# One of four Gram cells of the fifth search: read from the kept row on chip or gathered, in a fused convolution and matching-pursuit kernel

## The chip, the cores and the metric

One core of one Trainium2 chip runs the whole kernel. The metric is the device time of one execution in microseconds; the table below has the median of three runs and, beside it, the one profiled execution from which all rows come.

## What is computed

The input is 16 images of 64 channels, 128 by 128. Two layers follow each other, each on a group-normalised input and with a residual sum. Layer 0 is a circular 3x3 convolution. Layer 1 cuts the image into patches of 4x4 pixels (1024 values each, 1024 patches an image) and finds for each patch five atoms of a dictionary of 512 by orthogonal matching pursuit:

```python
G = D.T @ D + DIAG_EPS * eye(N);  h_bar = (D.T @ X).T;  h = h_bar
for k in range(1, K_MAX + 1):                  # K_MAX = 5
    index = argmax(abs(h * ~mask), axis=1)     # the next atom
    ...
    G_stack = G[I, index[:, None]]             # cells: this atom with each earlier one
    w = solve_triangular(L, G_stack, lower=True)
    ...                                        # L grows by a row
    x_stack = solve_triangular(L.T, y, lower=False)
    h = h_bar - einsum('bk,bkn->bn', x_stack, G[I])
return x + (D @ coeffs)                        # reshaped to the image
```

## The kernel before

An image is 1024 patches: eight tiles of 128 patches (a patch a partition), in two groups of four (T = 4). A unit of the pursuit is (image, group, k): the k-th search, k from 0 to 4, for the four tiles of one group. In the kernel's tables a unit stands as (back, group, k), where back says how many images it lies behind the image that is being convolved. HEAD (18 units), UNITS (10 units, the loop period, run 11 times) and TAIL (32 units) set the order of units; two groups are always under way, so that one searches while the other's data comes. UNITS is (1,0,0), (2,1,3), (1,0,1), (2,1,4), (1,0,2), (1,1,0), (1,0,3), (1,1,1), (1,0,4), (1,1,2).

The work of one unit, by engine:

- ScalarE (ACT) writes the scores |h| of a tile (L969). VectorE (DVE) takes the maximum of each tile (L1105, `MAX8`), finds its place (L1114, `FIND_INDEX8`), and writes the atom's number to `which` (L1117) and, for k > 0, the flat places of its Gram cells with the k earlier atoms to `cell` (L1123).
- GpSimd (POOL) waits for `cell` and gathers: `find_cells` (L778) issues one indirect DMA for each tile and each earlier atom, 4k in all, one number a partition each, into `v`; `find_rows` (L794) issues four, one a tile, for the atom's whole row of the Gram matrix (512 numbers) into `u`. k = 4 needs no rows. POOL also gathers the atoms' words for one tile a group (L817, `fetch`) and adds the results to HBM (L802).
- VectorE turns the cells into one more row of the Cholesky factor in small steps (`factor_row`, L1153 to L1185), each pair of L1153 and L1157 a step of forward substitution. For k < 4 this is `algebra`; for k = 4 it is `coefficients`, whose tiles carry the suffix `_last`, and which solves for the coefficients too. Then `project` (L1245, L1254) takes the earlier kept rows out of the new row in `u`, in place, and updates `h` with it. So a kept row holds the Gram row after forward substitution, and a number of it at the new atom's place is what `factor_row` would make of the gathered cell.
- The coefficients become 512-wide planes (`ce`, from one-hot tiles `hot`, L1002 and L1010) and weighted sums of words (`pk`, L1023). TensorE (PE) turns the planes (`turn`) and multiplies them with the dictionary (`recon`, L1321); it also convolves (`convolve`, L1391 to L1400) and correlates the patches with the atoms (`correlate`, L1335, from ACT's `z`, L900).

`HEAD_VECTOR_PLAN`, `VECTOR_PLAN`, `TAIL_VECTOR_PLAN` and their likes for ACT and POOL are tables that put such extra pieces at numbered places between the searches' own instructions; PE's order is written out by hand. ("al", g, k, n) stands for n small steps of the algebra.

In the last group of all (image 15, group 1), k = 2 to 4, the kernel already reads instead of gathering: `read_cells` (L1141) compares `count` (0 to 511 in each partition, f16) with the new atom's number, multiplies with the kept row and sums, one instruction a tile and earlier atom:

```python
dve.scalar_tensor_tensor(junk_sums[:, m % 2], count[:], which[:, img % CO_RING, g, k, t:t + 1],
                         kept(img, g, j, t), ALU.is_equal, ALU.mult,
                         accum_out=v[:, g, k - 1, j, t:t + 1])
```

## Time and profile before

| | |
|---|---|
| median of three runs | 3295.68 us (3295.4 to 3302.02) |
| profiled execution, its own time | 3296.47 us |
| its span | 3294.3 us |
| mean granted TensorE clock | 0.934 |
| PE, DVE, ACT, POOL busy | 87%, 79%, 54%, 63% of the span |
| indirect DMAs for cells, rows, words | 1256, 504, 160 |

The span falls into a head (0 to 514 us, 18 units), eleven loop periods (514 to 2597 us) and a tail. A period is taken from the first maximum of one search (1,0,0) to that of the next; the eleven are 187.7 to 193.6 us long. An indirect DMA counts as busy on POOL only while POOL makes it; between two of them the profile shows 0.30 us in which POOL waits for nothing ("issue").

### The profile page before, as it was taken

What the parts mean: (1) busy time and instruction counts of PE and PEld (TensorE: products, weight loads), DVE (VectorE), ACT (ScalarE), POOL (GpSimd) and SP (SyncE); (2) the same over time, 40 slices, a digit from 0 to 9 for tenths busy, and PEclk for the clock granted to TensorE, in tenths of its full rate; (3) what the DMA queues carried; (4) which work ended last, traced back from release to release, by engine and by line L of the source; (5) the groups of instructions that cost most, each with busy time, mean ns of one, the idle gap of its engine ahead of it and who ended that gap; (6) DMA issues with size and microseconds to landing.
All of it is one profiled execution on the core that took longest, in us unless ns stands there. A gap on an engine that the chain in (4) does not pass through costs nothing.

```text
span 3294.3 us, 34009 instructions
## 1 busy us (share of the span) xinstructions
PE 2872.8 (87%) x9552; PEld 1315.8 (40%) x9552; DVE 2594.3 (79%) x6666; ACT 1786.3 (54%) x2995; POOL 2091.0 (63%) x2005
## 2 busy tenths in 40 slices
PE   4998879899989899989999989999999998986456
PEld 1343334344434344444434444444434434443233
DVE  1246887887888788888978888888878988888884
ACT  4456554746556465646646564655646564454232
POOL 0035666667767776676766676776776667767752
PEclk9998989999999999999999999999999999998778
DMA  4434535545556454654656454555645463544344
GB/s 148 143 101 169 200 121 177 160 142 172 157 182 199 160 159 134 198 169 152 184 172 183 142 183 144 174 158 186 199 156 156 141 192 113 155 143 109 99 119 96
DMA packets 161948, 514.31 MB, mean 156 GB/s; under 512 B 58464, under 2 KB 58720, under 8 KB 144736
## 3 DMA queue, kind: packets, MB, share of 16 engines
q0 software_dynamic: 114048, 288.08, 32.1%
q1 hardware_dynamic: 47712, 224.06, 19.0%
q8 instruction: 77, 1.26, 0.2%
q14 instruction: 111, 0.91, 0.1%
HBM read 373.58 MB, written 138.41 MB: 155 GB/s over the span
## 4 chain that ended last, share of the span: by engine, by line
POOL 37%; DVE 22%; issue 15%; PE 12%; DMA 9%; ACT 3%; POOLq 0%; ACTq 0%; DVEq 0%
POOL v L778 31%; DVE u L1245 7%; DVE idx L1114 5%; DMA u<-marked_rows,which 4%; PE gen_ps L1321 4%; POOL u L794 4%; DVE top L1105 4%; DMA atom<-atom_rows,which 3%; PE conv_ps L1391 3%; DVE h L1254 3%; DMA v<-gram_rows,cell 2%; PE gen_ps L1335 2%; POOL atom L817 1%; PE conv_ps L1398 1%; PE gen_ps L1352 1%
## 5 line engine op out<-in xcount | busy, mean ns | idle before, releaser
L778 POOL DMA_INDIRECT v<-gram_rows,cell x1256 | 1336.0, 1064 | 688.6 <-issue 360.6
L1335 PE MATMUL gen_ps<-dn,z 128*128 128x512 f32 x2048 | 926.1, 611 | 62.5 <-ACT z L900 59.6
L969 ACT ACTIVATE score<-h 128x512 f32<-128x512 f32 x640 | 384.3, 605 | 928.8 <-DVE h L1254 589.5
L1321 PE MATMUL gen_ps<-ct,dt 128*128 128x384 f32 x2048 | 766.7, 524 | 69.0 <-ACT rb L888 29.1
L1391 PE MATMUL conv_ps<-xh,wc 128*128 128x512 f32 x1536 | 731.8, 628 | 90.2 <-ACT xa L922 74.1
L794 POOL DMA_INDIRECT u<-marked_rows,which x504 | 509.0, 1010 | 188.3 <-issue 152.9
L1335 PEld LDWEIGHTS gen_ps<-dn,z 128*128 128x128 f32 x2048 | 395.3, 196 | 568.4 <-issue 495.5
L1245 DVE SCALAR_TENSOR_TENSOR u<-u,nl 128x512 f32<-128x512 f32 x748 | 515.4, 746 | 75.0 <-DMA u<-marked_rows,which 73.6
L1321 PEld LDWEIGHTS gen_ps<-ct,dt 128*128 128x128 f32 x2048 | 397.5, 205 | 383.7 <-issue 162.6
L1105 DVE MAX8 top<-score 128x8 f32<-128x512 f32 x640 | 420.5, 688 | 109.9 <-ACT score L969 99.5
L1391 PEld LDWEIGHTS conv_ps<-xh,wc 128*128 128x128 f32 x1536 | 300.3, 201 | 466.0 <-issue 464.9
L1114 DVE FIND_INDEX8 idx<-h 128x8 uint32<-128x520 f32 x640 | 434.2, 692 | 0.0
L1254 DVE SCALAR_TENSOR_TENSOR h<-u,na,h 128x512 f32<-128x512 f32 x504 | 353.8, 744 | 8.9 <-DMA u<-marked_rows,which 8.6
L1400 PE MATMUL conv_ps<-xh,wq 64*64 64x512 f32 x1536 | 359.3, 597 | 0.0
L1398 PE MATMUL conv_ps<-xh,wq 64*64 64x512 f32 x1536 | 359.2, 597 | 0.0
L900 ACT ACTIVATE z<-xa,fac 128x512 f32<-128x512 f32 x256 | 293.0, 1254 | 58.1 <-PE gen_ps L1335 49.9
L888 ACT ACTIVATE rb<-gen_ps 128x512 f32<-128x512 f32 x256 | 268.8, 1105 | 89.9 <-PE gen_ps L1323 72.0
L1010 DVE SCALAR_TENSOR_TENSOR ce<-hot,xc,ce 128x512 f32<-128x512 f16 x384 | 276.6, 746 | 13.5 <-ACT ce L869 6.7
L922 ACT ACTIVATE xa<-conv_ps,shift 128x1024 f32<-128x1024 f32 x128 | 141.6, 1106 | 185.4 <-PE conv_ps L1400 185.3
L817 POOL DMA_INDIRECT atom<-atom_rows,which x160 | 168.3, 1052 | 57.9 <-issue 46.9
L1398 PEld LDWEIGHTS conv_ps<-xh,wq 64*64 64x64 f32 x1536 | 102.0, 131 | 238.5 <-issue 238.5
L1023 DVE SCALAR_TENSOR_TENSOR atom<-atom,xc 128x1024 f32<-128x1024 f32 x128 | 163.4, 1276 | 28.0 <-DMA atom<-atom_rows,which 23.0
(122 smaller groups left out, 2056.6 us busy)
## 6 DMA issues: line engine op xcount, KB each, us to landing
xh<-x_paired SPq DMA_DIRECT2D x128, 650.0 KB, 4.9
y_rows<-xa SPq DMA_DIRECT2D x64, 1024.0 KB, 9.1
y_rows<-rb POOLq DMA_DIRECT2D x64, 1024.0 KB
xs<-x_pairs SPq DMA_DIRECT2D x120, 512.0 KB
v<-gram_rows,cell POOLq DMA_INDIRECT x1256
u<-marked_rows,which POOLq DMA_INDIRECT x504, 4.2
xa<-x_pairs SPq DMA_DIRECT2D x4, 1024.0 KB, 8.0
atom<-atom_rows,which POOLq DMA_INDIRECT x160, 8.8
```

What stands on the lines that cost most here:

```text
L778: pool.indirect_dma_start(v[:, g, k - 1, j, t:t + 1], None, cells, bass.IndirectOffsetOnAxis(ap=cell[:, g, k // (KMAX - 1), j, t:t + 1], a ...
L794: pool.indirect_dma_start(kept(img, g, k, t), None, marked, bass.IndirectOffsetOnAxis(ap=which[:, img % CO_RING, g, k, t:t + 1], axis=0))\
L969: act.activation(score[t % 2][:], h[:, g * T + t, 0:ATOMS], ACT.Abs).then_inc(score_ready[g], 1)
L1105: dve.max(top8[:, t, :], score[t % 2][:]).then_inc(top_found[g], 1)
L1114: dve.max_index(idx8[:, t, :], h[:, g * T + t, ATOMS:HW], h[:, g * T + t, :]).then_inc(located[g], 1)
L1245: dve.scalar_tensor_tensor(kept(img, g, k, t), kept(img, g, j, t), nl[:, g, k - 1, j, t:t + 1], kept(img, g, k, t), ALU.mult, ALU.add).the ...
L1254: dve.scalar_tensor_tensor(hh, kept(img, g, k, t), na[:, img % 2, g, k, t:t + 1], hh, ALU.mult, ALU.add)\
L1321: pe.matmul(to[:, 0:TURNED * P], dt_[:, a, d, :], ct[:, g % CT_RING, a, :], start=(a == 0), stop=(a == NA - 1))
L1335: last = pe.matmul(to[:], z[:, t % 2, d // PATCH, d % PATCH, :], dn[:, d, :], start=(d == 0), stop=(d == ND - 1))
L1391: pe.matmul(conv_ps[:, a], wc[:, tap, a * CIN:a * CIN + P], rows[:, a + 1:a + 2 * CP:2, tap:tap + W], start=(tap == 0), stop=False)
L1398: pe.matmul(conv_ps[above, a], wq[second, tap, :], rows[second, a:a + 2 * CP - 1:2, tap:tap + W], start=False, stop=(tap == TAPS - 1))
L1400: last = pe.matmul(conv_ps[below, a], wq[first, tap, :], rows[first, a + 2:a + 2 * CP + 1:2, tap:tap + W], start=False, stop=(tap == TAPS ...
```

## The change

In the fifth search (k = 4) of each group but the last of all, three of the four cells a tile are gathered, those of the first three atoms. The fourth, of the newest and the fourth atom, is read by VectorE out of the kept row of the fourth atom, as the last group does it. The read number needs no forward substitution, so that the three others take two steps less a group. The read's wide result goes to a tile of its own, `junk` (f16). For other k the numbers of gathers stay (4k).

```diff
-CELLS = T * sum(range(KMAX - 1))
-FORWARD = [max(0, 2 * (k - 1)) for k in range(KMAX)]
+READ = {4: 1}
+GATHERED = [k - READ.get(k, 0) for k in range(KMAX)]
+CELLS = T * sum(GATHERED[:KMAX - 1])
+FORWARD = [max(0, 2 * (m - 1)) for m in GATHERED]
+CELL_STEPS = [k for k in range(1, KMAX) if GATHERED[k] > 0]
...
+        junk = sb("junk", [P, ATOMS], F16)
...
+        def gathered(img, g, k):
+            return 1 if last_pursuit(img, g, k) else GATHERED[k]
...
             def find_cells(img, g, k):
...
-                    for j in range(1 if read_in_place(img, g, k) else k):
+                    for j in range(gathered(img, g, k)):
...
             def read_cells(img, g, k):
                 dve.wait_ge(which_ready[g], at(img, KMAX, k + 1))
...
+                if last_pursuit(img, g, k):
...
+                else:
...
                     for t in range(T):
...
+                        m = (img * GROUPS + g) * T + t
+                        if m:
+                            dve.wait_ge(cell_read, m)
+                        dve.scalar_tensor_tensor(junk[:], count[:], which[:, img % CO_RING, g, k, t:t + 1],
+                                                 kept(img, g, k - 1, t), ALU.is_equal, ALU.mult,
+                                                 accum_out=v[:, g, k - 1, k - 1, t:t + 1]).then_inc(cell_read, 1)
                         yield
+                    dve.wait_ge(cell_read, (img * GROUPS + g + 1) * T)
...
             def factor_row(img, g, k, wait, step, n, tmp_, squares, total, pivot):
-                for j in range(0 if read_in_place(img, g, k) else k - 1):
+                m = gathered(img, g, k)
+                for j in range(m - 1):
...
             def coefficients(img, g):
...
-                if read_in_place(img, g, KMAX - 1):
+                if gathered(img, g, KMAX - 1) < KMAX - 1:
                     yield from read_cells(img, g, KMAX - 1)
...
+                dve.wait_ge(v_last[g], at(img, 16 * T * GATHERED[KMAX - 1], 16 * T * gathered(img, g, KMAX - 1)))
...
 VECTOR_PLAN = {
...
-    158: [(2, ("ce", 1, 0, 4)), (2, ("pk", 1, 2)), (1, ("al", 0, 4, 2)), (2, ("ce", 1, 1, 0)), (1, ("al", 0, 4, 1))],
+    155: [(1, ("al", 0, 4, 1))], 158: [(2, ("pk", 1, 1)), (2, ("ce", 1, 0, 2))],
+    159: [(1, ("al", 0, 4, 1)), (2, ("pk", 1, 2)), (1, ("al", 0, 4, 1))],
```

All plan tables and PE's order were fitted anew; HEAD, UNITS, TAIL and the loading of images are as they were. Three places show how the instructions moved. In the listings a row is a line of the kernel, an operation, the tiles it writes and reads, a shape and how often in a row.

VectorE in the loop, behind the search (1,0,4), in the search (1,1,2) that follows; first before, then the change (L1190 is the read, L1010 and L1042 a plane of `ce`, L1123 and L1156 the list of cells that POOL waits for):

```order
L1010 SCALAR_TENSOR_TENSOR ce<-hot,xc,ce 128x512 x2
L1105 MAX top<-score 128x8 x2
L1109 TENSOR_TENSOR h<-top,plus_minus 128x4x8
L1002 TENSOR_SCALAR hot<-count,which 128x512 x2
L1010 SCALAR_TENSOR_TENSOR ce<-hot,xc,ce 128x512 x2
L1114 MAX_INDEX idx<-h 128x8 x4
L1002 TENSOR_SCALAR hot<-count,which 128x512 x2
L1010 SCALAR_TENSOR_TENSOR ce<-hot,xc,ce 128x512 x2
L1117 TENSOR_TENSOR which<-idx 128x4
L1023 SCALAR_TENSOR_TENSOR atom<-atom,xc 128x1024
L1119 TENSOR_TENSOR pos<-idx 128x4
L1123 SCALAR_TENSOR_TENSOR cell<-which 128x8
```

```order
L1137 MAX top<-score 128x8
L1190 SCALAR_TENSOR_TENSOR junk,v<-count,which,u 128x512
L1137 MAX top<-score 128x8
L1034 TENSOR_SCALAR hot<-count,which 128x512 x2
L1042 SCALAR_TENSOR_TENSOR ce<-hot,xc,ce 128x512 x2
L1141 TENSOR_TENSOR h<-top,plus_minus 128x4x8
L1190 SCALAR_TENSOR_TENSOR junk,v<-count,which,u 128x512
L1146 MAX_INDEX idx<-h 128x8 x4
L1190 SCALAR_TENSOR_TENSOR junk,v<-count,which,u 128x512
L1149 TENSOR_TENSOR which<-idx 128x4
L1151 TENSOR_TENSOR pos<-idx 128x4
L1156 SCALAR_TENSOR_TENSOR cell<-which 128x8
```

Before, three planes and a sum of words stand ahead of the list of cells; now one plane and the reads do, and the other pieces stand behind it.

POOL in the loop, from the gathers of the search (1,0,3) to those of the next (2,1,3); before, then the change (`v` are cells, `u` rows, `atom` words, `y_rows` the addition to HBM):

```order
L778 DMA v<-gram_rows,cell 128x1 x12
L794 DMA u<-marked_rows,which 128x512 x4
L802 DMA y_rows<-rb 128x2048
L778 DMA v<-gram_rows,cell 128x1 x4
L817 DMA atom<-atom_rows,which 128x1024
L794 DMA u<-marked_rows,which 128x512 x4
L817 DMA atom<-atom_rows,which 128x1024 x2
L802 DMA y_rows<-rb 128x2048
L778 DMA v<-gram_rows,cell 128x1 x24
L794 DMA u<-marked_rows,which 128x512 x4
```

```order
L810 DMA v<-gram_rows,cell 128x1 x12
L826 DMA u<-marked_rows,which 128x512 x4
L834 DMA y_rows<-rb 128x2048
L810 DMA v<-gram_rows,cell 128x1 x4
L826 DMA u<-marked_rows,which 128x512 x4
L849 DMA atom<-atom_rows,which 128x1024 x3
L810 DMA v<-gram_rows,cell 128x1 x20
L826 DMA u<-marked_rows,which 128x512 x4
L849 DMA atom<-atom_rows,which 128x1024
L834 DMA y_rows<-rb 128x2048
```

The run of 24 cells (16 of the fifth search, 8 of the other group's third) is one of 20, and one addition to HBM has moved from ahead of it to behind the rows that follow it.

ACT in the loop, around the four scores of the search (2,1,4); before, then the change (L900 and L932 make `z`, an input of `correlate`):

```order
L922 ACTIVATE xa,sums<-conv_ps,shift 128x2x512
L969 ACTIVATE score<-h 128x512 x4
L900 ACTIVATE z<-xa,fac 128x128x4 x4
L910 ACTIVATE h<-gen_ps 128x512 x2
L869 ACTIVATE ce<-hot,xc 128x512
```

```order
L1001 ACTIVATE score<-h 128x512
L954 ACTIVATE xa,sums<-conv_ps,shift 128x2x512
L932 ACTIVATE z<-xa,fac 128x128x4 x2
L663 ACTIVATE few,minus_shift<-sums 128x4
L892 ACTIVATE ct<-ct_ps 128x4x128
L1001 ACTIVATE score<-h 128x512 x2
L663 ACTIVATE junk_sums,sums<-xa,minus_shift 128x1024 x2
L932 ACTIVATE z<-xa,fac 128x128x4 x2
L942 ACTIVATE h<-gen_ps 128x512 x2
```

The first of the two `z` tiles behind the four scores now stands between the second and the third of them.

## Rows read from the trace of the kernel before

**Rows 1.** The page: the busy line of part 1, the chain of part 4 by engine.

```profile
PE 2872.8 (87%) x9552; PEld 1315.8 (40%) x9552; DVE 2594.3 (79%) x6666; ACT 1786.3 (54%) x2995; POOL 2091.0 (63%) x2005
...
POOL 37%; DVE 22%; issue 15%; PE 12%; DMA 9%; ACT 3%; POOLq 0%; ACTq 0%; DVEq 0%
```

**Rows 2.** Two loop periods: start:end, length; busy PE, PEld, DVE, ACT, POOL; PEclk; DMA.

```profile
707.30:895.60 188.30, 173.96 (x591) 79.84 (x590) 159.48 (x414) 110.46 (x186) 132.68 (x127) 0.95 0.55 169
895.60:1084.90 189.30, 173.63 (x591) 79.41 (x590) 159.12 (x414) 110.88 (x186) 130.73 (x127) 0.95 0.55 168
```

**Rows 3.** The same view, the two stretches behind the two fifth searches of a period.

```profile
1059.66:1098.86 39.20, 39.20 (x122) 17.99 (x121) 30.78 (x89) 18.19 (x29) 30.20 (x29) 1.00 0.32 89
967.48:1004.17 36.69, 36.69 (x110) 16.48 (x112) 30.18 (x83) 29.59 (x52) 28.03 (x28) 0.94 0.26 81
```

**Rows 4.** Timeline of POOL (start, us): first and seventeenth gather of the two stretches.

```profile
967.92 1.05 POOL L778 DMA_INDIRECT v<-gram_rows,cell  x1 [6.51 <-DVE cell L1123]
...
989.51 0.94 POOL L778 DMA_INDIRECT v<-gram_rows,cell  x1 [0.30 <-issue]
...
1060.10 1.03 POOL L778 DMA_INDIRECT v<-gram_rows,cell  x1 [0.77 <-DVE cell L1123]
...
1082.90 0.94 POOL L778 DMA_INDIRECT v<-gram_rows,cell  x1 [0.31 <-issue]
```

**Rows 5.** Timeline of VectorE in the two stretches: the instructions that waited, releaser in brackets.

```profile
994.83 0.70 DVE L1105 MAX8 top<-score 128x8 f32<-128x512 f32 x1 [3.27 <-ACT score L969]
...
1001.41 0.19 DVE L1153 TENSOR_TENSOR tmp<-nl,v 128x4 f32<-128x4 f32 x1 [2.23 <-DMA v<-gram_rows,cell]
...
1059.66 0.17 DVE L1123 SCALAR_TENSOR_TENSOR cell<-which 128x16 uint32<-128x16 uint32 x1
...
1084.04 0.17 DVE L1153 TENSOR_TENSOR tmp_last<-nl,v 128x12 f32<-128x12 f32 x1 [2.27 <-DMA v<-gram_rows,cell]
...
1094.01 0.16 DVE L1153 TENSOR_TENSOR tmp<-nl,v 128x4 f32<-128x4 f32 x1 [1.91 <-DMA v<-gram_rows,cell]
...
1098.86 2.74 DVE L1245 SCALAR_TENSOR_TENSOR u<-u,nl 128x512 f32<-128x512 f32 x4 [2.86 <-DMA u<-marked_rows,which]
```

**Rows 6.** By tile and by form on VectorE: the existing reads, a substitution step of the solve.

```profile
L1141 DVE SCALAR_TENSOR_TENSOR junk_sums<-count,which,u x12: 737/742/751, 3157.5 to 3221.5; 128x512 bf16<-128x512 f16 x12
...
L1141 DVE DVE_READ_ACCUMULATOR junk_sums<-count,which,u x12: 74/78/82, 3158.2 to 3222.1; 128x1 f32 x12
...
L1153 DVE TENSOR_TENSOR tmp_last<-nl,v 128x4 f32<-128x4 f32 x31 | 4.8, 156 | 0.2
```

**Rows 7.** Timelines of ACT and PE around the search ahead of the first stretch.

```profile
955.64 1.26 ACT L969 ACTIVATE score<-h 128x512 f32<-128x512 f32 x2 [13.09 <-DVE h L1254]
...
963.41 4.36 ACT L900 ACTIVATE z<-xa,fac 128x512 f32<-128x512 f32 x4
...
965.74 14.78 PE L1335 MATMUL gen_ps<-dn,z 128*128 128x512 f32 x27 [9.05 <-ACT z L900]
```

**Rows 8.** Waits of VectorE behind the loop (2597 to 3294) and ahead of it (0 to 514).

```profile
DVE tmp_last L1153 <- DMA v<-gram_rows,cell: 28.6, 5, 7.3
...
DVE top L1105 <- ACT score L969: 35.4, 16, 6.8
...
DVE tmp_last L1153 <- DMA v<-gram_rows,cell: 9.4, 3, 4.7
```

**Rows 9.** Timelines of VectorE and POOL: planes, and gathers beside them and elsewhere.

```profile
979.38 1.41 DVE L1010 SCALAR_TENSOR_TENSOR ce<-hot,xc,ce 128x512 f32<-128x512 f16 x2
...
984.39 1.40 DVE L1010 SCALAR_TENSOR_TENSOR ce<-hot,xc,ce 128x512 f32<-128x512 f16 x2
...
980.07 1.54 POOL L778 DMA_INDIRECT v<-gram_rows,cell  x1 [0.30 <-issue]
...
984.41 0.95 POOL L778 DMA_INDIRECT v<-gram_rows,cell  x1 [0.30 <-issue]
...
1079.70 2.90 POOL L778 DMA_INDIRECT v<-gram_rows,cell  x1 [0.30 <-issue]
```

More of the change, by code:

```diff
@@ L1134, in read_cells @@
                 dve.wait_ge(which_ready[g], at(img, KMAX, k + 1))
[L1135 to L1144 removed]
+                if k > 1:
+                    dve.wait_ge(row_step[g], at(img, ROWS, T * sum(range(k))))
```

251 lines of the change are left out of this document (128 added, 123 removed), and 509 rows, old and new, of tables (BANKS, HEAD_SCALAR_PLAN, HEAD_VECTOR_PLAN, SCALAR_PLAN).

## The prediction

> **What bounds the kernel now.** I read the page first, then the loop by periods, then the two places in a period where a fifth search hands over to POOL, then the waits. The page [rows 1] shows no engine that is simply full: PE is busy 87% of the span, VectorE 79%, POOL 63%. The chain that ended last goes through POOL for 37% and through "issue" for 15%; most of that issue is the 0.30 us between two gathers of POOL [rows 4], so that about half of the chain is POOL making indirect DMAs. In a loop period of about 188.5 us [rows 2] the three engines have 174 (PE), 159 (VectorE) and 132 us (POOL, without its issue gaps) to do. What ends a period is a relay: VectorE searches, POOL gathers, VectorE waits for the landing, and so on; the reader is to see that VectorE has 29 us of idle time in a period although it is the engine that drives the relay, and PE 15 us.
>
> The change takes gathers out at two places of the period, the searches (2,1,4) and (1,0,4). Behind each POOL runs without a pause through 16 cells of the fifth search, 8 cells of the other group's third search and that search's rows, which VectorE needs to go on. From the first of the 16 to the seventeenth gather takes 989.51 - 967.92 = 21.6 us in one place and 1082.90 - 1060.10 = 22.8 us in the other [rows 4], so a gather with its gap costs 1.35 and 1.43 us there. The two stretches, from the list of cells to the first use of the other group's rows, are 36.7 and 39.2 us long, and VectorE is busy in 30.2 and 30.8 of them [rows 3]. What it waits for in the second is POOL three times, the cells of the fifth search (2.27 us), the other group's cells (1.91) and rows (2.86); in the first it waits 2.23 us for cells but also 3.27 us for a score of ACT, which is late because the correlation on PE is [rows 5]. PE is busy all through both stretches [rows 3].
>
> **The change, part by part.** *Gathers taken out.* There are 32 groups, and the last of all already reads, so 31 x 4 = 124 gathers go. At 1.35 to 1.43 us each that is 5.4 to 5.7 us a group on POOL, 171 us in all at most.
>
> *Reads added.* The same instruction stands at the end of the trace, with the same kinds of operands but a bf16 result: 742 ns, and 78 ns for reading out the accumulator [rows 6]. Four of them are 3.3 us a group. In return a pair of substitution steps goes; such a step is 156 ns busy [rows 6], two make 0.3. Net 3.0 us more of VectorE a group, 93 us in all. The reads wait only for the number of the new atom and for the kept row, both made by VectorE itself before, so they add no wait on another engine. The slot of the fourth kept row is shared by the two groups, but the other group's fourth row is fetched only after a search that stands behind the reads in VectorE's order.
>
> *What the refit moves.* Behind (1,0,4) the list of cells that POOL needs next used to stand behind three planes and a sum of words; now one plane and three reads are ahead of it, so the list is there when POOL's twelve gathers end and POOL does not stop between them. All in all the same planes and sums of words lie in the two stretches as before. POOL's addition to HBM moves behind the rows that VectorE waits for, and only the rows of a search without algebra come after it. One `z` tile moves ahead of the last two scores of (2,1,4), on ACT.
>
> *The second stretch.* VectorE needs 30.8 + 3.0 = 33.8 us for its work, against 39.2: 5.4 us can go. POOL's part shortens by 5.7. The smaller counts: 5.4 us.
>
> *The first stretch.* 30.2 + 3.0 = 33.2 against 36.7 gives 3.5 us, if the late score comes earlier too. If that wait of 3.27 us stays, only 0.2 us is left. I take the middle, 1.8. Together 7.2 us a period by VectorE and POOL.
>
> *What PE allows.* PE has 174 us of work in a period [rows 2] and full stretches on both sides, so it can follow only as far as its own idle time shrinks. The largest piece is one wait of 9.05 us for `z`; ACT had scored two tiles by 956.9 us and made `z` only from 963.41 on, behind the other two scores, which wait for VectorE [rows 7]. With one `z` between them, PE can start about 963.4 - 956.9 = 6.5 us sooner. That is a bit less than 7.2, so I take 6.5 us a period: 11 x 6.5 = 71.5 us.
>
> *Tail and head.* In the tail six groups change. VectorE waits there 28.6 us in five waits for the cells of a fifth search, 5.7 each [rows 8], more than the 3.0 of the added work. Half a period's 7.2, 3.6 us a group, gives 21.6. In the head three groups change; there the scores from ACT cost more (35.4 us) than these cells (9.4 in three waits) [rows 8], so a group gains between nothing and 3.6; I take 1.5, together 4.5.
>
> *A price of the port.* Most gathers take 0.94 or 0.95 us, some more: one took 1.54 us beside the plane that VectorE began at 979.38, another only 0.95 beside the plane begun at 984.39; the longest of the two stretches took 2.90 us [rows 9]. A plane has an f16 and an f32 input from on-chip memory, as the read has. So a read can lengthen the gather beside it by nothing to 0.6 us; at the second stretch's 5.7 against 5.4 POOL has 0.3 us to spare, and with half of the planes' rows showing no cost I take nothing in the sum, keeping the rest for a rival. The Trainium skill, "GPSIMD Engine Reference", section 1 (Specifications), has a rule that speaks against this change: POOL's access to on-chip memory is shared with VectorE and contends with VectorE instructions that have two inputs there. By that rule the 124 reads and the gathers beside them hold each other up; the trace agrees with it at the gather of 1.54 us and shows nothing of it at that of 0.95.
>
> *Sum.* 71.5 + 21.6 + 4.5 = 97.6 us off the profiled execution's own 3296.5 us: 3198.9. The median of the runs lies 0.8 us below that execution, so the forecast is **3198 us**, 3.0% faster.
>
> **The rivals.**
>
> 1. *POOL's whole saving arrives.* Then a period loses 5.4 + 3.5 = 8.9 us, a tail group 5.4, a head group 3.6: 98 + 32 + 11 = 141 us, 3155 us. For it: POOL's share of the chain. Against: PE busy through both stretches.
>
> 2. *PE holds the period.* If the correlations and convolutions come no sooner, VectorE waits for scores instead of cells, and only tail and head gain: 26 us, 3270 us. For it: PE is busy 174 of 188.5 us, and the wait of 3.27 us is PE's already. Against: the 9.05 us that PE waits for ACT.
>
> 3. *The reads slow POOL.* At 0.6 us a read, 124 x 0.6 = 74 us go back and 3272 us is left; at 0.8 us, still under half of what the gather of 2.90 us was late [rows 9], 99 us go back and the change is none. For it: the reads stand where POOL gathers without a pause. Against: many gathers beside a plane cost nothing more.
>
> 4. *VectorE becomes the bound; slower.* The place is the search that follows the fifth search of the other group, where the reads now stand between the maxima and ahead of the list of cells. It decides from the point at which VectorE's idle time in a stretch, 6.5 and 8.4 us now, is below the 3.0 us that come in, for instance because the refit has already filled it, or because what was a wait for POOL is a wait for scores. Then each of the 31 groups costs up to 3.0 us: 93 us, 3389 us; in the loop alone 66 us, 3362 us. For it: VectorE is busy 159 us a period and would be at 165, and it drives the relay. Against: at present POOL ends four of the five long waits in the two stretches [rows 5].
>
> That the change does not do what it says is ruled out by POOL's order: the run of 24 cells is one of 20.
>
> **How the numbers follow.** Forecast 0.50, rival 1 0.10, rival 2 0.18, rival 3 0.09, rival 4 0.13. A measurement of this kernel tells about 0.2%, 6.6 us, from no change. Forecast, rivals 1 and 2 and a third of rival 3 are faster: 0.81. The rest of rival 3 is no change, 0.06; rival 4 is slower, 0.13. The range goes from just below rival 1 to just above the better half of rival 3, 3150 to 3290; left out are rival 4 and the worse half of rival 3.
>
> **What would show it.** Right: 1132 gathers of cells in place of 1256; 124 more reads of about 0.74 us; loop periods near 182 us; the waits of VectorE for cells of the fifth search all but gone; PE's wait for `z` down to 3 us or so, and PE busy about 96% in the loop. A period of 188 with more waits of VectorE for scores would be rival 2; gathers whose mean is well above the present one beside reads, rival 3; VectorE busy over 90% of a period with no wait left and the period longer, rival 4. The prediction is wrong if the period does not shorten, or shortens by more than 9 us.

## The result, and the profile after

The changed kernel takes 3055.18 us (median of 3 runs, 3054.91 to 3058.29) against 3295.68: a ratio of 0.9267, 95% interval 0.9246 to 0.9288, 240.5 us or 7.3% faster. The forecast was 3198 us with a range from 3150, so the direction was right and the size less than half of what came. The profiled execution spans 3052.7 us.

The page after, the two lines that answer to [rows 1]:

```profile
PE 2785.0 (91%) x9552; PEld 1278.2 (42%) x9552; DVE 2642.5 (87%) x6852; ACT 1779.5 (58%) x2995; POOL 1949.7 (64%) x1881
...
DVE 30%; POOL 25%; PE 21%; issue 12%; DMA 7%; ACT 3%; POOLq 0%; DVEq 0%; ACTq 0%; SPq 0%
```

POOL's share of the chain has fallen from 37 to 25%, VectorE's and PE's have risen. VectorE has 48 us more to do (2594.3 before), PE 88 us less (2872.8), although its instructions are the same.

Where the time went by stages: the eleven loop periods. The view gives start:end, length, busy PE, PEld, DVE, ACT, POOL, PEclk and DMA; its last line sums the stretches asked for. First before, its last line over all eleven periods:

```profile
sum 2083.40, PE 1927.94 PEld 883.51 DVE 1754.23 ACT 1217.72 POOL 1449.94; mean PE 175.27 PEld 80.32 DVE 159.48 ACT 110.70 POOL 131.81
```

Then after, two periods that answer to [rows 2] and the last line over all eleven:

```profile
832.40:1004.40 172.00, 167.84 (x592) 76.89 (x591) 161.81 (x426) 109.77 (x186) 122.49 (x119) 1.00 0.61 184
1004.40:1177.40 173.00, 168.82 (x590) 77.56 (x589) 162.17 (x426) 110.19 (x186) 123.61 (x119) 0.99 0.60 183
...
sum 1899.60, PE 1858.07 PEld 852.27 DVE 1786.49 ACT 1216.29 POOL 1350.30; mean PE 168.92 PEld 77.48 DVE 162.41 ACT 110.57 POOL 122.75
```

The loop gives 2083.4 - 1899.6 = 183.8 us, 16.7 a period; the forecast had 6.5. The head (0 to the first period) shortens from 514.0 to 490.2 us, the tail from 3294.3 - 2597.4 = 696.9 to 3052.7 - 2389.8 = 662.9 us: 23.8 and 34.0 us against 4.5 and 21.6. The sum is 241.6 us.

The two stretches that [rows 3] show, from the period that starts at 1004.4, the same view (the later one, behind (1,0,4), first; there as here it runs some us into the next period):

```profile
1156.81:1188.94 32.13, 32.07 (x84) 13.96 (x86) 30.98 (x87) 20.25 (x30) 24.67 (x24) 1.00 0.25 82
1068.31:1103.80 35.49, 35.49 (x115) 16.09 (x117) 30.79 (x84) 24.99 (x42) 27.44 (x26) 1.00 0.75 232
```

They have shortened by 39.20 - 32.13 = 7.1 and 36.69 - 35.49 = 1.2 us. The prediction said 5.4 and 1.8. Of the 16.3 us by which this period is shorter than the one shown before (189.30 - 173.00), 8.3 lie here, and 8.0 lie in the rest of the period, where no gather was taken out and where the prediction has nothing. That is where it failed, before any experiment.

POOL at the start of the two stretches, VectorE's longest wait in them, and the reads, after (timelines of POOL and VectorE, and the view by tile):

```profile
1068.75 1.40 POOL L810 DMA_INDIRECT v<-gram_rows,cell  x1 [0.91 <-DVE cell L1156]
...
1157.26 1.29 POOL L810 DMA_INDIRECT v<-gram_rows,cell  x1 [1.87 <-DVE cell L1156]
...
1100.83 0.16 DVE L1202 TENSOR_TENSOR tmp<-nl,v 128x4 f32<-128x4 f32 x1 [4.53 <-DMA v<-gram_rows,cell]
...
L1190 DVE SCALAR_TENSOR_TENSOR junk<-count,which,u x124: 725/734/759, 302.6 to 2913.8; 128x512 f16<-128x512 f16 x124
L1190 DVE DVE_READ_ACCUMULATOR junk<-count,which,u x124: 74/81/88, 303.3 to 2914.5; 128x1 f32 x124
```

POOL's stop ahead of the first run of cells was 6.51 us before [rows 4] and is 0.91. The wait for a score of 3.27 us, that for rows of 2.86 and that for the fifth search's cells [rows 5] are gone; of the two for the other group's cells one is left and has grown from 2.23 to 4.53 us. The reads cost what [rows 6] said.

VectorE's waits behind the loop (2389.8 to 3052.7) and ahead of it (two lines), which answer to [rows 8], and PE's only wait for `z` [rows 7]:

```profile
DVE tmp_last L1202 <- DMA v<-gram_rows,cell: 4.9, 3, 2.7
...
DVE top L1137 <- ACT score L1001: 53.9, 17, 16.5
...
DVE tmp_last L1202 <- DMA v<-gram_rows,cell: 1.0, 1, 1.0
...
PE gen_ps L1383 <- ACT z L932: 1.7, 1, 1.7
```

The waits for the fifth search's cells have gone from 28.6 to 4.9 us and from 9.4 to 1.0; the head's waits for scores have grown.

One view turned out to tell most of what follows: the line of POOL's gathers of cells among the groups by line. Its columns: count, busy us and mean ns; idle us just before them, and what ended that: "issue" is the gap between two gathers, "DVE cell" the wait for VectorE's list of cells. Before:

```profile
L778 POOL DMA_INDIRECT v<-gram_rows,cell x1256 | 1336.0, 1064 | 688.6 <-issue 360.6 <-DVE cell L1123 327.3 <-PE gen_ps L1323 0.6
```

After:

```profile
L810 POOL DMA_INDIRECT v<-gram_rows,cell x1132 | 1199.1, 1059 | 571.3 <-issue 322.9 <-DVE cell L1156 248.1 <-PE gen_ps L1371 0.3
```

Busy and idle together fall from 2024.6 to 1770.4 us, by 254, and the span by 242. The gathers that went make 136.9 + 37.7 = 175 us of it; the other 79 us are POOL waiting less for VectorE's lists, which the prediction did not count.

### The profile page after: what moved, and what is told of

Read it like the earlier page. It is cut to its first block, busy times and chain, and to the rows that moved or that the text cites. A ratio compares the mean times of both kernels' runs of the same rounds, so it can differ in the third digit from the quotient of the medians.

```text
span 3052.7 us, 34133 instructions
## 1 busy us (share of the span) xinstructions
PE 2785.0 (91%) x9552; PEld 1278.2 (42%) x9552; DVE 2642.5 (87%) x6852; ACT 1779.5 (58%) x2995; POOL 1949.7 (64%) x1881
## 4 chain that ended last, share of the span: by engine, by line
DVE 30%; POOL 25%; PE 21%; issue 12%; DMA 7%; ACT 3%; POOLq 0%; DVEq 0%; ACTq 0%; SPq 0%
POOL v L810 23%; PE gen_ps L1383 9%; DVE u L1293 9%; DVE idx L1146 6%; PE conv_ps L1439 5%; DVE top L1137 4%; DVE h L1302 4%; PE gen_ps L1369 4%; DMA u<-marked_rows,which 3%; DMA v<-gram_rows,cell 2%; PE conv_ps L1446 2%; POOL u L826 2%; DMA y_rows<-rb 2%; DVE ce L1042 1%; DVE atom L1055 1%
## 5 line engine op out<-in xcount | busy, mean ns | idle before, releaser
L810 POOL DMA_INDIRECT v<-gram_rows,cell x1132 | 1199.1, 1059 | 571.3 <-issue 322.9
L1383 PE MATMUL gen_ps<-dn,z 128*128 128x512 f32 x2048 | 902.4, 599 | 29.3 <-ACT rb L920 26.7
L1369 PE MATMUL gen_ps<-ct,dt 128*128 128x384 f32 x2048 | 746.3, 512 | 38.1 <-ACT rb L920 22.4
L1439 PE MATMUL conv_ps<-xh,wc 128*128 128x512 f32 x1536 | 692.8, 600 | 41.6 <-ACT xa L954 37.5
L1383 PEld LDWEIGHTS gen_ps<-dn,z 128*128 128x128 f32 x2048 | 388.9, 192 | 518.6 <-issue 514.1
L1369 PEld LDWEIGHTS gen_ps<-ct,dt 128*128 128x128 f32 x2048 | 388.1, 199 | 337.0 <-issue 129.8
L1439 PEld LDWEIGHTS conv_ps<-xh,wc 128*128 128x128 f32 x1536 | 284.2, 191 | 395.0 <-issue 389.6
L932 ACT ACTIVATE z<-xa,fac 128x512 f32<-128x512 f32 x256 | 297.6, 1263 | 72.8 <-PE gen_ps L1383 63.7
L1042 DVE SCALAR_TENSOR_TENSOR ce<-hot,xc,ce 128x512 f32<-128x512 f16 x384 | 276.5, 747 | 8.3 <-ACT ce L901 1.4
```

What stands on the lines that cost most here:

```text
L810: pool.indirect_dma_start(v[:, g, k - 1, j, t:t + 1], None, cells, bass.IndirectOffsetOnAxis(ap=cell[:, g, k // (KMAX - 1), j, t:t + 1], a ...
L1369: pe.matmul(to[:, 0:TURNED * P], dt_[:, a, d, :], ct[:, g % CT_RING, a, :], start=(a == 0), stop=(a == NA - 1))
L1383: last = pe.matmul(to[:], z[:, t % 2, d // PATCH, d % PATCH, :], dn[:, d, :], start=(d == 0), stop=(d == ND - 1))
L1439: pe.matmul(conv_ps[:, a], wc[:, tap, a * CIN:a * CIN + P], rows[:, a + 1:a + 2 * CP:2, tap:tap + W], start=(tap == 0), stop=False)
```

## Experiments

Theories at the start. **G**: the gathers taken out and the reads make the time, and the new order of fillers is neutral, as the prediction had it. **R**: more than half of the gain is the new order. All kernels are compared with the kernel before on the same chip.

### Which half: the reads or the order

x1 puts the changed code into the old order: every plan table, the banks and PE's order are those of before, and the four reads stand where the first substitution step of a fifth search stood (other slots alike).

```diff
 VECTOR_PLAN = {
...
-    155: [(1, ("al", 0, 4, 1))], 158: [(2, ("pk", 1, 1)), (2, ("ce", 1, 0, 2))],
+    158: [(2, ("ce", 1, 0, 4)), (2, ("pk", 1, 2)), (1, ("al", 0, 4, 6)), (2, ("ce", 1, 1, 0)), (1, ("al", 0, 4, 1))],
```

> The changed kernel's instructions (12 gathers and 4 reads in a fifth search) in the order of the kernel before: all plan tables, the banks and the order on PE of before; the four reads stand where the first substitution step of a fifth search stood. Theory G (the gathers taken out give the gain, the refitted order is neutral): about the changed kernel's time, 3055 to 3100 us. My prediction's own sum, without the z tile that comes earlier: 3200 to 3230 us. Theory R (more than half of the gain is the refitted order): 3200 to 3296 us, loop periods of 180 to 188 us and VectorE's waits of 6.09 and 2.27 us in the stretch without a fifth search still there.

x2 is the changed kernel in its own order, without the reads (two substitution steps a group are back in the tables):

```diff
-READ = {4: 1}
+READ = {}
```

> The changed kernel with the dictionary of read cells empty: 16 gathers and no read in a fifth search, in the refitted order; the two substitution steps that the reads replaced are back. Theory G: 3290 us or more, as before the change. Theory R: 3090 to 3160 us, since the order stays and each group gives back at most the 5.4 us of four gathers less the 3 us of four reads. If both parts need each other (the order was fitted to reads, so that VectorE now waits for the cells): 3200 to 3296 us, with waits for the fifth search's cells of 2 us and more.

Measured: x1 3230.99 us, ratio 0.9806 (0.9769 to 0.9843), 61 us faster than before (3292.4 on that chip); x2 3171.82 us, 0.9633 (0.9597 to 0.9668), 121 us faster. The order alone gives half of the gain and the reads alone a quarter; 240.5 - 61 - 121 = 58 us come only when both are there. G falls. R holds for x1; x2 gave back a little more than R allowed. POOL's cells in x1, and one of the stops that POOL makes there between a fifth search's twelve cells and the other group's eight (timeline):

```profile
L942 POOL DMA_INDIRECT v<-gram_rows,cell x1132 | 1201.4, 1061 | 717.7 <-DVE cell L1288 402.1 <-issue 314.4 <-DMA y_rows<-xa 0.9
...
962.99 0.95 POOL L942 DMA_INDIRECT v<-gram_rows,cell  x1 [2.04 <-DVE cell L1288]
```

The same line in x2, and two of VectorE's waits over the span (total, times, longest):

```profile
L947 POOL DMA_INDIRECT v<-gram_rows,cell x1256 | 1292.9, 1029 | 613.1 <-issue 362.8 <-DVE cell L1293 250.3
...
DVE tmp_last L1339 <- DMA v<-gram_rows,cell: 129.1, 30, 10.0
...
DVE u L1430 <- DMA u<-marked_rows,which: 13.3, 22, 1.6
```

In the old order the change takes 134.6 + 46.2 = 181 us of gathers from POOL and gives back 402.1 - 327.3 = 75 as waits for lists. VectorE's timeline shows why: the list of a fifth search and the list that follows it, before, in x1 and in the changed kernel:

```profile
967.48 0.17 DVE L1123 SCALAR_TENSOR_TENSOR cell<-which 128x16 uint32<-128x16 uint32 x1
...
985.72 0.15 DVE L1123 SCALAR_TENSOR_TENSOR cell<-which 128x8 uint32<-128x8 uint32 x1
```

```profile
944.32 0.17 DVE L1288 SCALAR_TENSOR_TENSOR cell<-which 128x12 uint32<-128x12 uint32 x1
...
962.57 0.15 DVE L1288 SCALAR_TENSOR_TENSOR cell<-which 128x8 uint32<-128x8 uint32 x1
```

```profile
1068.31 0.17 DVE L1156 SCALAR_TENSOR_TENSOR cell<-which 128x12 uint32<-128x12 uint32 x1
...
1082.65 0.17 DVE L1156 SCALAR_TENSOR_TENSOR cell<-which 128x8 uint32<-128x8 uint32 x1
```

The old order keeps the second list 18.2 us behind the first, with or without the reads. Sixteen gathers last longer than that (21.6 us, [rows 4]), twelve do not (16.5 us in x1, 944.76 to 961.26), so there POOL stops. In the new order the distance is 14.3 us, and POOL finds its list. Summed over POOL's timeline of the eleven periods, the stop ahead of this list is 0 us before, 56.1 in x1 and 1.8 in the changed kernel.

In the new order the wait for lists is 250.3 us without reads and 248.1 with them, so nothing comes back in this way. The new order has also gathered VectorE's waiting at one place, the cells of the fifth search (129 us, 65 before), which is what the reads remove: 6.0 us in the changed kernel.

### What a gather and a read are worth in the new order

x3 issues four more gathers behind the 12 of each fifth search, into a buffer that nothing reads, so that only POOL and the queues carry them:

```diff
+                    if k == KMAX - 1 and not last_pursuit(img, g, k):
...
+                        pool.indirect_dma_start(
+                            spare[:, n % 4, t:t + 1], None, cells,
+                            bass.IndirectOffsetOnAxis(ap=cell[:, g, 1, k - 2, t:t + 1], axis=0)).then_inc(spare_in, 16)
```

> The changed kernel with POOL's load of before: behind the 12 gathers of each fifth search four more are issued into a buffer that nothing reads, so that POOL and the DMA queues carry 16 again while VectorE waits for 12. If POOL's time is still on the path: up to 31 x 5.4 = 167 us slower, about 3220 us. If the refit has taken POOL off the path: 3055 to 3090 us, POOL's busy time in a loop period back from 123 to about 127 us or more and its idle time smaller. My prediction's cap by PE says in between, since POOL's run of cells was priced at its full 1.35 to 1.43 us a gather.

x4 issues every read twice:

```diff
+                        dve.wait_ge(cell_read, 2 * m + 1)
                         dve.scalar_tensor_tensor(junk[:], count[:], which[:, img % CO_RING, g, k, t:t + 1],
                                                  kept(img, g, k - 1, t), ALU.is_equal, ALU.mult,
                                                  accum_out=v[:, g, k - 1, k - 1, t:t + 1]).then_inc(cell_read, 1)
```

> The changed kernel with every read issued twice: 124 more of 0.73 us and 0.08 us of accumulator read-out, 3.3 us more of VectorE in each of 31 groups. If VectorE is now the bound everywhere: 31 x 3.3 = 101 us slower, about 3156 us. If the reads lie in time in which VectorE would wait for POOL's cells or PE's scores, as the prediction has it for half of them: 3055 to 3090 us.

Measured: x3 3165.77 us, 0.9610 (0.9574 to 0.9646), 111 us above the changed kernel and within 6 us of x2, which gathers as many cells and reads none. What pays is POOL's time; that VectorE reads what it would have waited for costs nothing the first time. x4 3104.3 us, 0.9423 (0.9388 to 0.9458), 49 us above. The lines of x3's cells and extra gathers, then of x4's cells:

```profile
L813 POOL DMA_INDIRECT v<-gram_rows,cell x1132 | 1173.5, 1037 | 568.4 <-issue 324.8 <-DVE cell L1166 243.6
...
L821 POOL DMA_INDIRECT spare<-gram_rows,cell x124 | 129.1, 1041 | 37.8 <-issue 37.8
```

```profile
L810 POOL DMA_INDIRECT v<-gram_rows,cell x1132 | 1208.0, 1067 | 613.1 <-issue 319.5 <-DVE cell L1156 293.3 <-PE gen_ps L1375 0.3
```

A gather takes (129.1 + 37.8) / 124 = 1.35 us of POOL, the prediction's price, and 111 / 124 = 0.89 us of it arrives. The second set of reads, 0.82 us each, costs 49 / 124 = 0.40 us each, and it does so through POOL: its waits for lists grow by 293.3 - 248.1 = 45 us. In the loop 29.0 us of waiting stand at the stop shown above: the second reads put the next list 17.4 us behind the fifth search's and not 14.9 (medians of the loop), and so behind the end of twelve gathers.

### The z tile

The prediction capped a period's gain at 6.5 us by "what PE allows", the wait of 9.05 us for `z` [rows 7]. x5 undoes that one move in the changed kernel, x6 makes it alone in the kernel before:

```diff
-    12: [(3, ("re", 0, 7))], 13: [(0, ("ev", 3)), (1, ("z", 6)), (0, ("st", 10)), (3, ("ct", 1, 2))],
-    15: [(0, ("st", 11)), (1, ("z", 7)),
+    12: [(3, ("re", 0, 7))], 13: [(0, ("ev", 3)), (0, ("st", 10)), (3, ("ct", 1, 2))],
+    15: [(0, ("st", 11)), (1, ("z", 6)), (1, ("z", 7)),
```

```diff
-    15: [(1, ("z", 6)), (1, ("z", 7)),
+    13: [(1, ("z", 6))], 15: [(1, ("z", 7)),
```

> The changed kernel with one tile put back: in the loop ACT makes z 6 behind all four scores of (2,1,4) again, not between them. My prediction priced this tile at 6.5 us a period, as what lets PE follow: by that 3055 + 11 x 6.5 = 3127 us, with PE's wait for z back at 6 to 9 us. If the earlier scores of the refitted order alone keep PE fed: 3050 to 3070 us.

> The kernel before with only that tile moved: z 6 of the loop ahead of the last two scores of (2,1,4). If PE's wait of 9.05 us for z is what holds the period, 11 x 6.5 = 72 us faster: 3220 to 3230 us. If the relay between VectorE and POOL holds it, PE only idles elsewhere: 3285 to 3300 us.

Measured: x5 3055.36 us, 0.9284 (0.9242 to 0.9327), as the changed kernel; x6 3297.03 us, 1.0014 (0.9990 to 1.0039), as before. PE's waits for `z` and for the convolved image over the span, before and then in x6:

```profile
PE conv_ps L1391 <- ACT xa L922: 74.1, 28, 4.9
PE gen_ps L1335 <- ACT z L900: 59.6, 15, 9.0
```

```profile
PE conv_ps L1391 <- ACT xa L922: 112.0, 39, 5.7
...
PE gen_ps L1335 <- ACT z L900: 10.4, 6, 3.2
```

49 us of PE's waits for `z` went and came back as waits for convolutions (`xa` above, and `mv` from 40.4 to 60.8 us), and the time did not move: in the old order PE did not set the period. The cap rested on the longest wait of an engine that had slack. x5 says less: in the new order the late tile hardly makes PE wait (9.9 us in 12 waits, the longest 1.7).

### Single moves of the order

Each of these takes one piece of the refit into the old order. The first is the stores. SP sends two halves of 1 MB to HBM (`y_rows`) in the stretch in which POOL fetches the rows of (2,1,3). Before: SP's timeline, the landing of the rows that POOL issues from 941 to 946.5 (view by tile), and VectorE's waits for rows over the span:

```profile
942.58 0.82 SPq L753 DMA_DIRECT2D y_rows<-xa  x2
...
DMA to landing us min/median/max: 9.5/10.0/10.4
...
DVE u L1245 <- DMA u<-marked_rows,which: 73.6, 52, 4.8
```

x7 lets SP wait, in the loop, until the next search's rows have landed:

```diff
                         sp.wait_ge(x1_ready, at(i, ROUNDS, r + 1))
+                        if g == 0 and 2 < i < 14:
+                            sp.wait_ge(row_loaded[0][T - 1], at(i - 1, 16 * (KMAX - 1), 32))
```

> The kernel before with one wait more on SP, in the loop alone: the two stores of 1 MB of the first half of an image, issued at 942.6 and 943.0 in the trace of before, while POOL fetches the rows of (2,1,3), wait until the rows of (1,0,1) have landed, so that they fall into POOL's run of 24 cells, as they do in the refitted order. Those rows landed 9.5 to 10.4 us after their issue, where 4.2 is the median. If that collision is a main part of what the refit removed: VectorE's two waits for rows go, 3.3 us a period at least and up to the 6 us by which VectorE starts its row work later after POOL's last row than in the refitted order: 36 to 66 us faster, 3226 to 3256 us. If the refit's gain lies in VectorE's fillers and POOL's order alone: 3285 to 3300 us.

The same three lines of x7 (the rows issued from 933 to 938.5):

```profile
955.76 1.75 SPq L755 DMA_DIRECT2D y_rows<-xa  x2
...
DMA to landing us min/median/max: 3.6/4.3/4.9
...
DVE u L1247 <- DMA u<-marked_rows,which: 55.0, 41, 4.4
```

The rows land in 4.3 us and not in 10.0 once the stores are out of their way. Measured: 3268.77 us, 0.9926 (0.9903 to 0.9949), 25 us faster, less than the 36 to 66 expected.

x10 moves three planes from the end of a period to the start of the next; x11 has both moves, x12 both with the reads, on x1:

```diff
+    4: [(3, ("ce", 1, 0, 3))], 5: [(3, ("ce", 1, 0, 4))],
+    7: [(3, ("ce", 1, 1, 0))],
...
-    155: [(2, ("ce", 1, 0, 3))], 156: [(2, ("pk", 1, 1))],
-    158: [(2, ("ce", 1, 0, 4)), (2, ("pk", 1, 2)), (1, ("al", 0, 4, 2)), (2, ("ce", 1, 1, 0)), (1, ("al", 0, 4, 1))],
+    156: [(2, ("pk", 1, 1))], 158: [(2, ("pk", 1, 2)), (1, ("al", 0, 4, 2)), (1, ("al", 0, 4, 1))],
```

> The kernel before with one thing of the refit on VectorE: the planes (1,0,3), (1,0,4) and (1,1,0) of a group's reconstruction move from the end of a loop period, where VectorE's list of cells for POOL comes behind them, to the start of the next, where VectorE waits 2.03 and 2.78 us for POOL's cells; head and tail are adapted. Three planes are 3 x 1.1 = 3.3 us of VectorE. If such places of fillers are a main part of the refit's gain: POOL's stop ahead of its last list of a period shortens from 7.6 us to about 5 us, 2.2 to 3.3 us a period, 24 to 36 us in all, 3258 to 3270 us. If VectorE's time matters only as a sum, or PE's turns now come late: 3285 to 3310 us.

> The kernel before with both single moves together, the stores of the first half later and the three planes in the next period. If they act at different places of the relay they add: 24 us for the stores and what the planes alone give, 3225 to 3250 us. If both shorten the same stop: about the better of the two, 3260 to 3270 us.

> The reads in the order of before (3231 us) with both single moves. If the reads pay more where VectorE has less to do ahead of its lists, as the refitted order has it: the 24 us of the stores, the planes' gain and some of the 54 us by which reads and refit together gain more than each alone, 3160 to 3195 us. If they only add: 3180 to 3207 us. If the moves give nothing with the reads: 3220 to 3235 us.

Measured: x10 3301.82 us, 1.0033 (1.0017 to 1.0049), slightly slower; x11 3252.32 us, 0.9895 (0.9873 to 0.9917), 38 us faster; x12 3189.73 us, 0.9694 (0.9668 to 0.9720), 41 us faster than x1. The planes gain 10 to 13 us once the rows come in time and lose a little when they do not. With the reads the two moves gain what they gain without: the 58 us that reads and refit make together are not here.

What x12 still had was a wait for scores; x13 moves copies out of PE's banks, which wait for PE in ACT's order, behind the scores of their search. x14 does that in the kernel before, x15 in x11.

```diff
-    2: [(3, ("ct", 1, 0)), (1, ("h", 3))],
+    2: [(1, ("h", 3))], 3: [(3, ("ct", 1, 0))],
...
-    9: [(0, ("ev", 2)), (3, ("re", 0, 7)), (3, ("ct", 1, 1))],
+    9: [(0, ("ev", 2))],
...
+    12: [(3, ("re", 0, 7)), (3, ("ct", 1, 1))],
...
-    29: [(0, ("st", 17)), (0, ("rt", 1)), (3, ("re", 1, 4)), (3, ("re", 1, 5)), (2, ("ct", 0, 0)), (3, ("re", 1, 6))],
-    31: [(2, ("ct", 0, 1)),
+    29: [(0, ("st", 17)), (0, ("rt", 1))],
+    31: [(3, ("re", 1, 4)), (3, ("re", 1, 5)), (2, ("ct", 0, 0)), (3, ("re", 1, 6)), (2, ("ct", 0, 1)),
```

> The reads in the order of before with both single moves (3190 us), and ACT's loop order changed at three places: copies out of PE's banks that wait for PE (ct (1,0); re (0,7) and ct (1,1); re (1,4) to (1,6) and ct (0,0)) go behind the scores of their search. If late scores are what is left of the refit's gain in the loop: VectorE's 8.6 us of waits for scores fall to 3 us or less, 11 x 4 to 6 = 44 to 66 us, 3124 to 3146 us. If PE then waits for its banks to be copied, or something else is late next: 3175 to 3200 us.

> The kernel before with these three changes of ACT's order alone. VectorE waits 99.5 us for scores in the whole span there, about 6 us a period. If that is a part by itself: 3240 to 3270 us. If POOL's run of cells holds the period and a score that comes sooner only lengthens the wait for cells: 3285 to 3300 us.

> The kernel before, with gathers and without reads, with all three moves: stores later, planes in the next period, scores ahead of the copies. Two of them gave 3252 us. If the three are most of the refit: toward the 3172 us of the refitted order with gathers, 3190 to 3225 us. If scores pay only with the reads: 3245 to 3260 us.

Measured: x13 3193.2 us, 0.9689 (0.9659 to 0.9719), no gain over x12; x14 3312.14 us, 1.0057 (1.0036 to 1.0079), slower; x15 3253.85 us, 0.9876 (0.9844 to 0.9909), as x11. VectorE's waits over the span in x12, then in x13:

```profile
DVE top L1277 <- ACT score L1141: 131.6, 60, 6.7
DVE tmp L1342 <- DMA v<-gram_rows,cell: 70.4, 29, 11.2
...
DVE gsc L1209 <- ACT gsc L1121: 39.4, 8, 20.8
```

```profile
DVE top L1290 <- ACT score L1154: 91.8, 43, 6.7
DVE tmp L1355 <- DMA v<-gram_rows,cell: 91.2, 26, 9.0
DVE gsc L1222 <- ACT gsc L1134: 72.9, 14, 20.8
```

The waits for scores fall by 39.8 us and come back as 20.8 for cells and 33.5 for the group norm, whose root stands behind the moved copies in ACT's slot 31. A wait removed here is a wait moved.

Next PE's order. x16 moves two pieces in x12 toward the new order (and ACT's copy `ct` (1,0) from slot 2 to 3); x17 puts PE's loop order in the changed kernel back toward the old one, as far as the other engines' order allows. First x16, then the six moves of x17:

```diff
-                turn(i - 3, 1, 0)
                 convolve(i, 1)
+                turn(i - 3, 1, 0)
...
-                bias(i + 1, (i + 1) % 2)
-                convolve(i + 1, 0)
                 recon(i - 2, 0, 2)
+                bias(i + 1, (i + 1) % 2)
+                convolve(i + 1, 0)
```

```diff
-                convolve(i, 2)
                 recon(i - 3, 0, 6)
+                convolve(i, 2)
...
-                convolve(i, 3)
-                turn(i - 3, 1, 2)
                 correlate(i - 1, 4)
+                convolve(i, 3)
                 correlate(i - 1, 5)
+                turn(i - 3, 1, 2)
...
+                convolve(i, 5)
                 recon(i - 3, 1, 0)
                 recon(i - 3, 1, 1)
-                convolve(i, 5)
...
-                bias(i + 1, (i + 1) % 2)
                 recon(i - 2, 0, 1)
-                recon(i - 2, 0, 2)
+                bias(i + 1, (i + 1) % 2)
                 convolve(i + 1, 0)
+                recon(i - 2, 0, 2)
```

> The reads in the order of before with both single moves (3190 us), and two changes of PE's loop order: the turn (1,0), which now waits for the planes that came later, goes behind the next convolution (with ACT's copy of it one search later), and the norm's bias goes behind one reconstruction more. If PE's stops are what is left in the loop: PE's idle time falls from 8.5 to about 4.5 us a period, 11 x 4 = 44 us and the clock with it, 3125 to 3150 us. If PE only follows VectorE and POOL: 3175 to 3200 us.

> The changed kernel with PE's order inside a loop period put back toward the old one, as far as the other engines' order allows: correlation 4 ahead of convolution 3, turn (1,2) behind correlation 5, convolution 5 ahead of two reconstructions, convolution 2 and the bias each behind one reconstruction more; the turns for the next group stay. If PE's order is a part by itself: PE stands 8 us a period and not 3.8, some 11 x 4 = 44 us slower, about 3100 us. If PE's order only has to fit the others': 3050 to 3070 us.

Measured: x16 3215.96 us, 0.9785 (0.9764 to 0.9806), 26 us slower than x12; x17 3098.08 us, 0.9418 (0.9395 to 0.9442), 43 us slower than the changed kernel. In x17 PE has found a new wait, for the rows of the image that SP loads (over the span); second, the same wait in the changed kernel:

```profile
PE conv_ps L1439 <- DMA xh<-x_paired: 42.7, 12, 4.0
```

```profile
PE conv_ps L1439 <- DMA xh<-x_paired: 1.6, 1, 1.6
```

So in the new order PE's places are worth 43 us, and mostly because of one of the six moves: convolution 5, put earlier, comes before its input (at 1097.13, after a wait of 3.87 us). The kernel before has no wait for `xh`, so most of these 43 us are the price of a misfit in the new order and no part of what the refit removed from the old one. In the old order moves toward the new one lose (x16): a piece of the order pays only beside the others.

Last, where the reads stand. In x1 they stand in a block, in the new order one by one. x18 spreads them in x1's loop to the slots of the new order, x19 does so in x12:

```diff
+    70: [(2, ("al", 1, 4, 1))], 72: [(2, ("al", 1, 4, 1))],
...
-    93: [(1, ("al", 0, 2, 2)), (2, ("al", 1, 4, 5)),
+    93: [(1, ("al", 0, 2, 2)), (2, ("al", 1, 4, 1)),
```

> The reads in the order of before (3231 us), but in the loop the four reads of a search no longer stand in one block where the first substitution step stood: they go one by one to the slots that they have in the refitted order (70, 72, 79 and 83 for (2,1,4); 148, 149, 151 and 155 for (1,0,4)). If the block, 3.3 us of VectorE ahead of a list of cells that POOL waits for, is what keeps the reads from paying in the old order: POOL's waits for lists fall from 402 us toward the 327 us of before, 3165 to 3195 us. If the place of the reads doesn't matter, or they delay an earlier list instead: 3220 to 3240 us.

> The same spreading beside the stores that go later and the planes in the next period (3190 us in one block). If spread reads are the missing part and add to the two moves: 3125 to 3155 us, POOL's waits for lists from 358 us to 300 us or less. If not: 3180 to 3200 us.

Measured: x18 3248.04 us, 0.9856 (0.9826 to 0.9885), 17 us slower than x1; x19 3189.35 us, 0.9686 (0.9657 to 0.9715), as x12. The theory falls. In x18 POOL waits longer for lists (402.1 in x1), since the reads now stand between the fifth search's list and the next: their distance grows from 18.5 to 20.4 us (medians of the loop), and POOL's stop there from 56.1 to 106.2 us.

```profile
L947 POOL DMA_INDIRECT v<-gram_rows,cell x1132 | 1192.4, 1053 | 767.6 <-DVE cell L1293 454.7 <-issue 311.7 <-PE gen_ps L1508 1.2
```

### One search further

x8 reads the newest cell in the fourth search too, in the changed kernel's order (the plan gives the reads to the first step, and the counter of reads counts both kinds):

```diff
-READ = {4: 1}
+READ = {3: 1, 4: 1}
```

> The changed kernel carried one search further: in the fourth search of each group, too, the cell of the newest atom and the atom before it is read by VectorE out of the kept row, so that 8 cells are gathered there, not 12; the order is the changed kernel's, the reads where the first substitution step stood. By the two prices measured so far, four gathers that nobody waits for at 111 / 31 = 3.6 us a group and 3.3 us more of VectorE at 49 / 31 = 1.6 us, a group gains some 2 us: 2985 to 3000 us. If VectorE and PE, busy 94 and 97% of a period, leave no room, or POOL now stops for VectorE's list of cells: 3050 to 3105 us.

Measured: 3089.32 us, 0.9384 (0.9340 to 0.9427), 34 us slower than the changed kernel:

```profile
L974 POOL DMA_INDIRECT v<-gram_rows,cell x1008 | 1071.6, 1063 | 697.9 <-DVE cell L1320 420.6 <-issue 276.6 <-PE gen_ps L1538 0.6
```

POOL has 127.5 + 46.3 = 174 us less to gather and waits 420.6 - 248.1 = 172.5 us longer for VectorE, so that this line gains nothing. The loss lies outside it; 26 us of it are longer waits of POOL for ACT's `rb` ahead of the additions to HBM (110.6 to 136.3 us). The trade is over once POOL waits for the engine that took its work. No version beat the changed kernel; x5 equals it.

## Why the prediction was wrong

**What the refit moves** is the step that failed. It says that "all in all the same planes and sums of words lie in the two stretches as before" and takes nothing for the order. The count is right (eight planes and two sums of words in each stretch, before and after), but the order acts on who waits. Alone it is worth 121 us (x2). POOL's line has 77 us less of waits for lists in x2 than before (327.3 to 250.3), and 43 us less for the same 1256 gathers (1336.0 to 1292.9), the latter for a reason that no run isolates. The step even names the list that "is there when POOL's twelve gathers end", and gives it no price: in the old order they end ahead of it (56.1 us of stops in x1's loop).

**What PE allows** is the second. The cap of 6.5 us came from a wait of 9.05 us for `z` and from PE's 174 us of work in a period. The wait is worth nothing (x6), and the work is no constant: the same matmuls take 168.9 us a period after the change, as the granted clock is 0.99 to 1.00 in the eleven periods and not 0.94 to 0.96.

**Gathers taken out.** 1.35 us of POOL a gather is right (x3). Of it 0.89 us arrives in the new order. (31 groups at 5.4 to 5.7 us make 167 to 177 us, so the "171 us in all at most" is a middle; the line of cells lost 175.)

**Reads added.** 0.73 and 0.08 us are right. But VectorE is busy 31.0 and 30.8 us in the two stretches, not 33.8 and 33.2: the reads came in, and two of eleven one-hot tiles and some small steps left. In the second stretch POOL and VectorE were forecast to give 5.4 us and the stretch gave 7.1; in the first 1.8, and it gave 1.2. But in the old order, for which these sums were made, reads and gathers together give (2083.4 - 2033.5) / 11 = 4.5 us a period, below the 7.2, since POOL then waits for lists. The loop of x1, last line of the view by stretches:

```profile
sum 2033.50, PE 1890.62 PEld 867.28 DVE 1808.94 ACT 1217.93 POOL 1361.87; mean PE 171.87 PEld 78.84 DVE 164.45 ACT 110.72 POOL 123.81
```

**Tail and head** gave 34.0 and 23.8 us where 21.6 and 4.5 were forecast. In x1 they give 8.4 and 4.5 us (688.5 and 509.5 us long), so the tail's term was too large for the reads and too small for the whole.

**A price of the port.** Nothing was taken in the sum, and the runs show little. x2 and x3 issue equally many gathers in the new order, x2 without the reads and x3 with them: 1292.9 us and 1173.5 + 129.1 = 1302.6 us of POOL, so 124 reads cost some 10 us, 0.08 us each. The mean gather is 1059 ns in the changed kernel and 1029 in x2, which would be 0.030 x 1132 = 34 us or 0.27 us a read; but it is 1049 in x5 with the same reads, 1067 with the reads doubled, and in the old order it does not rise (1064 before, 1061 in x1). The Trainium skill, "GPSIMD Engine Reference", section 1 (Specifications), says that POOL's access to on-chip memory contends with VectorE instructions of two inputs there. The runs agree as to the sign in the new order, and by their size it was no reason against this change.

**Rivals.** Rival 1, POOL's whole saving, had the right engine and stopped at 3155 us, since it too left the order out. Rival 2 falls with periods of 172.7 us, rival 3 with the 0.08 to 0.27 us. Rival 4's mechanism exists: it is x8, where the list of cells comes late, and half of x4. **What would show it**: 1132 gathers, 124 reads of 0.734 us, PE at 168.9 of 172.7 us (98%, where 96 was said) and a wait for `z` of 1.7 us at most came, the last not for the reason given, since with the tile put back the longest is 1.7 us too (x5). Periods near 182 did not come (172.7), and "shortens by more than 9 us" named the case that came.

**What stays open.** Of the order's 121 us single moves placed 38 in the old order (stores and planes). Some 80 us have no move of their own, and no run exchanges the whole order of one engine, so how they divide is not shown. The 58 us that reads and order make only together are 116.2 - 62.8 = 53 us between the spans of the profiled executions. The stop behind a fifth search's twelve gathers is the largest piece that the traces show, 56.1 us against 1.8, and the runs that lengthen it lose (x4, x18); no run shortens it alone in the old order. It is not the whole account. In the new order the gathers' busy time falls by less (93.8 us, not 134.6), and outside the line POOL's waits for `rb` grow with the reads in both orders, from 108.7 to 139.1 us in the old and from 91.4 to 110.6 in the new.

## What to carry to other kernels

When a change comes with a new order, price the order too: ask for each wait of the engine that drives the relay whether the new tables put work into it or take work out from ahead of what another engine waits for, and do it over the whole period. Set the distance between two lists that the driving engine writes beside the time that its partner is busy with the first: work taken from the partner pays only as far as the partner stays the later of the two. Follow one engine's line as an account, busy, gaps and waits for the partner: in all twenty kernels here the span is POOL's cell line (busy and idle, x3's extra gathers counted) plus 1254 to 1318 us, so a gather saved counts only as long as the wait for lists does not grow by as much. The rest moves too, by up to 64 us, and a move can lie in it almost alone: of the 41 us between the spans of x17 and the changed kernel the line shows 7. A long wait of an engine with slack is no cap; move it alone before resting a sum on it.

## What was not expected of the hardware

- Rows gathered by POOL landed 9.5 to 10.4 us after their issue when two stores of 1 MB were issued beside them, and in 3.6 to 4.9 us when the stores went 21 us later in the period (68.3 us after its start at 887.5, not 47.0 after 895.6).
- PE's busy time for the same matmuls of a loop period fell from 175.3 to 168.9 us as its idle time fell from 189.4 - 175.3 = 14.1 to 172.7 - 168.9 = 3.8 us: the granted clock went from 0.95 to 0.99 and 1.00 of 2.4 GHz.
- VectorE's reads of 512 numbers with two on-chip inputs and an accumulator hardly disturbed POOL's gathers: 1256 of these took 1292.9 us without the reads (x2) and 1302.6 us with 124 of them (x3).
